# Context projections by a seven-product scheme over pairs of row tiles, in three passes over the rows

### What does this kernel compute?

```python
k1 = ctx @ wk_ctx1            # then rms-normalised per head of 128, scaled, kept transposed
v1 = ctx @ wv_ctx1
k2, v2 = split(ctx @ Wkv2.T)  # k2 -> where(k2 > 0, k2 + 1, exp(k2)), then kv2 = k2.T @ [v2, 1] per head of 32
k3, v3 = split(ctx @ wkv3.T + bkv3)  # k3 kept transposed
```

### What was edited?

The five products a tile become three passes over the rows, with k1 and v1, then k2 and v2, then k3 and v3. The unit of a pass is a pair of tiles (12 units a pass, 36 in all). In the first unit of a pass the four products of 2 tiles by 2 weights are made directly, in 16 calls. In every other unit the 2 x 2 blocks (two tiles by two halves of the 512 input columns, times two halves by two weights) are multiplied by Strassen's scheme in Winograd's form: seven products of two calls each, 14 calls with 512 columns. Four sums of context blocks are made by GpSimd for each unit, four sums of weight blocks by VectorE once a pass, and the seven products are put together by VectorE, with one copy by ScalarE. k3 is now made by rows too, so it is turned by transposes as k1 is. A unit uses four banks, alternating with the other four. The context is loaded once in each pass, per unit, into three buffers; keys and values are stored per tile; the ternary chunks are spread over the units by their number. The second key half of a unit can't be multiplied before VectorE has taken the first key half out of the same bank.

```diff
@@ -389,306 +401,607 @@
...
-            wk1, wv1 = R.get(KT * D, kt=KT, e=D), R.get(KT * D, kt=KT, e=D)
-            wkv2, wkv3 = R.get(2 * KT * D, kt=KT, e=2 * D), R.get(2 * KT * D, kt=KT, e=2 * D)
+            w0, w1 = R.get(2 * KT * D, kt=KT, e=2 * D), R.get(2 * KT * D, kt=KT, e=2 * D)
+            turned = R.get(8 * D, m=4, kt=2, e=D)
...
+            NU = 3 * UNITS
+            finished = {(3 * b + 2) // 2 + UNITS: b for b in range(NB)}
+            quantized = {UNITS + 1 + 5 * w + r: (w, r) for w in range(2) for r in range(KT + 1)}
+
+            def tiles(n):
+                return [divmod(2 * (n % UNITS) + j, NS) for j in range(2)]
+
+            def plain(n):
+                return n % UNITS == 0
+
+            def kind(n):
+                return n // UNITS
...
+                def load(n):
+                    (b, s), (b1, s1) = tiles(n)
+                    if b == b1:
+                        sp.dma_start(cT[:, n % 3], io.ctxT[:, b, :, s * SP:(s + 2) * SP]
+                                     ).then_inc(sem(f"context_cT{n % 3}"), 16)
+                    else:
+                        for j, (b, s) in enumerate(tiles(n)):
+                            sp.dma_start(cT[:, n % 3, :, j * SP:(j + 1) * SP], io.ctxT[:, b, :, s * SP:(s + 1) * SP]
+                                         ).then_inc(sem(f"context_cT{n % 3}"), 16)
...
+                    if kind(n) == 0:
+                        if n == 0:
+                            pe.wait_ge(sem("context_small"), 16 * 7)
+                        vector.wait(pe, n, "v1" if plain(n) else "kn0")
+                    else:
+                        vector.wait(pe, n, "v1" if plain(n) else "w")
+                    src = two[0 if kind(n) == 0 else n % 2]
+                    transposes(pe, [(v[:, g * SP:(g + 1) * SP], src[:, g * P:(g + 1) * P]) for g in range(NG)], ident
+                               ).then_inc(made.sem, 1)
+                    if kind(n) == 0:
+                        vector.wait(pe, n, "kn1")
+                    else:
+                        vector.wait(pe, n, "k1")
+                    src = two[1] if kind(n) == 0 else c21
+                    transposes(pe, [(k[:, g * SP:(g + 1) * SP], src[:, g * P:(g + 1) * P]) for g in range(NG)], ident
+                               ).then_inc(made.sem, 1)
...
+                for n in range(NU):
+                    w = w1 if kind(n) == 1 else w0
+                    at = cT[:, n % 3]
+                    b0, b1, b2, b3 = (b[0:SP, :] for b in banks(n))
+                    loaded(pe, n)
+                    if plain(n):
+                        pe.wait_ge(sem(("context_w0", "context_w1", "context_wv")[kind(n)]), (16, 16, 32)[kind(n)])
+                        free(n, 0)
+                        product(pe, b0, [(at[:, kt, 0:SP], w[:, kt, 0:D]) for kt in range(KT)]).then_inc(made.sem, 1)
+                        if n == 0:
+                            pe.wait_ge(sem("context_wv"), 16)
+                        free(n, 1)
+                        product(pe, b1, [(at[:, kt, 0:SP], w[:, kt, D:2 * D]) for kt in range(KT)]).then_inc(made.sem, 1)
+                        close(n - 1)
+                        free(n, 2)
+                        product(pe, b2, [(at[:, kt, SP:], w[:, kt, 0:D]) for kt in range(KT)]).then_inc(made.sem, 1)
+                        free(n, 3)
+                        product(pe, b3, [(at[:, kt, SP:], w[:, kt, D:2 * D]) for kt in range(KT)]).then_inc(made.sem, 1)
+                        continue
+                    s1, s2, s3, s4 = (sums[:, n % 2, m] for m in range(4))
+                    t1, t2, t3, t4 = (turned[:, m] for m in range(4))
+                    free(n, 0)
+                    product(pe, b0, [(at[:, i, 0:SP], w[:, i, 0:D]) for i in range(2)]).then_inc(made.sem, 1)
+                    free(n, 1)
+                    product(pe, b1, [(at[:, 2 + i, 0:SP], w[:, 2 + i, 0:D]) for i in range(2)]).then_inc(made.sem, 1)
+                    pe.wait_ge(sem("context_sums"), n - kind(n))
+                    pe.wait_ge(sem("context_turned"), kind(n) + 1)
+                    free(n, 2)
+                    product(pe, b2, [(s2[:, i], t2[:, i]) for i in range(2)]).then_inc(made.sem, 1)
+                    free(n, 3)
+                    product(pe, b3, [(s3[:, i], t3[:, i]) for i in range(2)]).then_inc(made.sem, 1)
+                    scalar.wait(pe, n, "p1")
+                    product(pe, b0, [(s1[:, i], t1[:, i]) for i in range(2)]).then_inc(made.sem, 1)
+                    close(n - 1)
+                    vector.wait(pe, n, "k0")
+                    product(pe, b1, [(at[:, 2 + i, SP:], t4[:, i]) for i in range(2)]).then_inc(made.sem, 1)
+                    vector.wait(pe, n, "u2")
+                    product(pe, b2, [(s4[:, i], w[:, 2 + i, D:2 * D]) for i in range(2)]).then_inc(made.sem, 1)
+                close(NU - 1)
...
+                for n in range(NU):
+                    if not plain(n):
+                        made.wait(act, n, "m1")
+                        vector.wait(act, n - 1, "k1")
+                        act.copy(u3, banks(n)[0][0:SP, :]).then_inc(scalar.sem, 1)
+                    if kind(n) == 0:
+                        vector.wait(act, n, "k0")
+                        if n:
+                            vector.wait(act, n - 1, "ss1")
...
+                def turn_weights(n):
+                    w = w1 if kind(n) == 1 else w0
+                    t1, t2, t3, t4 = (turned[:, m] for m in range(4))
+                    dve.wait_ge(sem(("context_wv", "context_w1", "context_wv")[kind(n)]), (16, 16, 32)[kind(n)])
+                    if n == 0:
+                        dve.wait_ge(sem("context_w0"), 16)
+                    else:
+                        made.wait(dve, n - 1, "k1")
+                    b11, b12, b21, b22 = w[:, 0:2, 0:D], w[:, 0:2, D:], w[:, 2:4, 0:D], w[:, 2:4, D:]
+                    link(dve.tensor_tensor(t1, b12, b11, ALU.subtract))
+                    link(dve.tensor_tensor(t2, b22, t1, ALU.subtract))
+                    dve.tensor_tensor(t3, b22, b12, ALU.subtract)
+                    dve.tensor_tensor(t4, b21, t2, ALU.subtract).then_inc(sem("context_turned"), 1)
+
...
+                def first_key(n):
+                    if n:
+                        late = "v1" if plain(n - 1) else "v0"
+                        vector.wait(dve, n - 1, ("kn1", "fk1", late)[kind(n - 1)])
+                    made.wait(dve, n, "k0")
+                    if kind(n) == 2:
+                        dst = two[n % 2]
+                        if n >= 2 * UNITS + 2:
+                            made.wait(dve, n - 2, "T0")
+                    else:
+                        dst = c11
+                    b0, b1, _, _ = (b[0:SP, :] for b in banks(n))
+                    if plain(n):
+                        ins = dve.tensor_copy(dst, b0)
+                    else:
+                        scalar.wait(dve, n, "p1")
+                        ins = dve.tensor_tensor(dst, b1, u3, ALU.add)
+                    ins.then_inc(vector.sem, 1)
+
...
+                def second_key(n):
+                    made.wait(dve, n, "k1")
+                    if kind(n) == 2 and not plain(n):
+                        made.wait(dve, n - 1, "T1")
+                    _, b1, b2, _ = (b[0:SP, :] for b in banks(n))
+                    ins = dve.tensor_copy(c21, b2) if plain(n) else dve.tensor_tensor(c21, b1, u3, ALU.add)
+                    ins.then_inc(vector.sem, 1)
...
+                def squares(n, j):
+                    scalar.wait(dve, n, f"sq{j}")
+                    dve.tensor_reduce(ss[:, j], one[j].rearrange("p (g e) -> p g e", g=NG), AX, ALU.add
+                                      ).then_inc(vector.sem, 1)
+
+                def normalize(n, j):
+                    dve.wait_ge(sem("context_norms"), 2 * n + j + 1)
+                    if n:
+                        made.wait(dve, n - 1, f"T{j}")
+                    src = c21 if j else c11
+                    dve.tensor_tensor(two[j].rearrange("p (g e) -> p g e", g=NG), src.rearrange("p (g e) -> p g e", g=NG),
+                                      rk[:, j].unsqueeze(2).to_broadcast([SP, NG, P]), ALU.mult).then_inc(vector.sem, 1)
+
...
+                def inside(n):
+
+                    m, r = divmod(n, 5)
+                    if plain(n):
+                        turn_weights(n)
+                    if r == 2 and m < 6:
+                        dve.wait_ge(sem("context_abs"), 4 * (m + 1))
+                        dve.tensor_reduce(wtot[:, m, 0:1], wsum[:, m, :], AX, ALU.add).then_inc(sem("context_sum"), 1)
+                    if r in (3, 4) and m < 6:
+                        ternary(dve, link, m, 2 * r - 6)
+                    if r == 0 and 1 <= m <= 6:
+                        ternary(dve, link, m - 1, 4)
+                    if n in (6, 11):
+                        greatest(dve, link, n == 11)
+                    if n == 33:
+                        dve.wait_ge(sem("spline_inputs"), 16 * 4)
```

(192 more changed lines are left out.)

523 lines of the change are left out of this document (274 added, 249 removed).

### Where does the old version spend its time?

How to read it: one execution, slowest core, us unless ns; L and a number is a source line. 1 busy time by engine, 2 the same in 40 slices (tenths; PEclk the granted TensorE clock), 3 DMA queues, 4 the chain that set the end, 5 groups by cost and what they waited for, 6 DMA issues and landing times.

```text
span 2084.4 us, 28604 instructions
## 1 busy us (share of the span) xinstructions
PE 1999.5 (96%) x10472; PEld 1144.6 (55%) x10472; DVE 1149.7 (55%) x2593; ACT 826.1 (40%) x1734; POOL 188.2 (9%) x464
## 2 busy tenths in 40 slices
PE   8999999999899998999999999999889989989999
PEld 3444444544566543555555555566544456657665
DVE  1325455259222384676665668678656569873321
ACT  1333233321111163555545556455532246653331
POOL 0011110100000021111110111111010000000000
PEclk9999999999999999999999999999989989999999
DMA  6354433642552151111111122140000232210000
GB/s 240 140 222 185 173 144 120 229 156 95 174 196 66 52 207 45 49 53 43 48 43 48 43 85 78 40 126 19 16 20 16 95 127 98 98 60 6 11 11 16
DMA packets 64797, 192.47 MB, mean 92 GB/s; under 512 B 11475, under 2 KB 29907, under 8 KB 58944
## 3 DMA queue, kind: packets, MB, share of 16 engines
q1 hardware_dynamic: 62931, 152.90, 21.5%
q0 software_dynamic: 1728, 37.75, 4.7%
HBM read 124.61 MB, written 49.50 MB: 84 GB/s over the span
## 4 chain that ended last, share of the span: by engine, by line
PE 85%; DVE 9%; DMA 2%; issue 2%; ACT 2%; SPq 1%; POOL 0%; DVEq 0%; ACTq 0%
PE psum L120 59%; PE psum L113 9%; PE psum L2800 5%; PE psum L1729 5%; PE psum L1685 5%; PE psum L2606 2%; PE psum L1174 1%; DVE R L1350 1%; DMA d_kv<-WK 1%; DVE small L2679 1%; DVE R L1349 1%; DMA R<-in_wkv 1%; DVE WK L2685 0%; DMA WK<-in_ctx 0%; SPq L439 0%
## 5 line engine op out<-in xcount | busy, mean ns | idle before, releaser
L120 PE MATMUL psum<-R,WK 128*125 128x512 f32 (+11 forms) x2534 | 905.9, 506 | 21.7 <-DMA WK<-in_ctxT 7.5
L120 PEld LDWEIGHTS psum<-R,WK 128*125 128x125 f32 (+4 forms) x2534 | 413.5, 171 | 422.5 <-issue 342.3
L113 PE MATMUL psum<-small,WK 112*125 112x112 f32 (+5 forms) x2032 | 277.9, 267 | 33.5 <-DVE WK L1869 6.3
L113 PEld LDWEIGHTS psum<-small,WK 112*125 112x125 f32 (+5 forms) x2032 | 222.7, 154 | 136.5 <-issue 77.8
L120 PE MATMUL psum<-WK,R 128*32 128x128 f32 (+3 forms) x1752 | 201.1, 357 | 4.1 <-ACT WK L2637 1.9
L120 PE MATMUL psum<-R 128*128 128x112 f32 (+4 forms) x832 | 145.3, 324 | 12.6 <-DVE R L2069 11.0
L120 PEld LDWEIGHTS psum<-WK,R 128*32 128x32 f32 (+3 forms) x1752 | 109.4, 136 | 68.3 <-issue 22.7
L120 PEld LDWEIGHTS psum<-R 128*128 128x128 f32 (+2 forms) x832 | 100.3, 178 | 58.7 <-issue 40.0
L120 PE MATMUL psum<-X,WK 128*112 128x375 f32 (+1 forms) x512 | 126.5, 369 | 0.1
L120 PEld LDWEIGHTS psum<-X,WK 128*112 128x112 f32 x512 | 86.3, 176 | 72.5 <-issue 36.4
L1795 ACT ACTIVATE WK<-psum,small 112x487 f32<-112x487 f32 x128 | 97.0, 758 | 73.0 <-DVE small L1887 63.3
(11 more groups left out here) (245 smaller groups left out, 2253.3 us busy)
## 6 DMA issues: line engine op xcount, KB each, us to landing
R<-in_wf POOLq DMA_DIRECT2D x6, 4096.0 KB, 13.7
d_w<-R POOLq DMA_DIRECT2D x6, 2048.0 KB, 19.5
R<-d_w SPq DMA_DIRECT2D x6, 2048.0 KB, 10.1
WK<-in_ctxT SPq DMA_DIRECT2D x16, 750.0 KB, 6.2
d_v<-WK SPq DMA_DIRECT2D x16, 750.0 KB
R<-in_wq SPq DMA_DIRECT2D x7, 1024.0 KB, 9.2
R<-in_wo SPq DMA_DIRECT2D x6, 1024.0 KB, 15.9
d_k<-X SPq DMA_DIRECT2D x8, 750.0 KB, 5.0
```

Of the source, the lines that this page charges most:

```text
L113: ins = pe.transpose(dst, src, idn[0:k, 0:k])
L120: ins = pe.matmul(dst, lhs, rhs, start=k == 0, stop=k == len(pairs) - 1)
```

### What were the times without the change?

| | before |
|---|---|
| median of 3 runs | 2098.51 us (2086.41 to 2098.76) |
| the profiled execution | 2086.25 us, span 2084.4 us |
| TensorE busy over the span | 1999.5 us (96%) |
| VectorE busy over the span | 1149.7 us (55%) |
| ScalarE busy over the span | 826.1 us (40%) |
| GpSimd busy over the span | 188.2 us (9%) |
| chain that ended last, TensorE's share | 85% |
| granted TensorE clock, mean | 0.985 |

### What was predicted before the run?

The context stage, the first 530 us or so, was taken as bound by TensorE. It gets 42 us shorter there, less 10 to 15 us of waits on VectorE: net gain about 29 us, 2070 us, range 2048 to 2102 us.

### Faster or slower?

New time over old: 1.0248, so slower.

| | before | after |
|---|---|---|
| median | 2098.32 us (4 runs) | 2145.94 us (4 runs, 2143.34 to 2147.42) |
| the profiled execution | 2086.25 us, span 2084.4 us | 2145.89 us, span 2144.1 us |
| TensorE, VectorE, GpSimd busy over the span | 1999.5, 1149.7, 188.2 us | 1977.9, 1323.7, 350.4 us |
| layer 0's attention begins on TensorE (its first group of 72 matmuls) | 530.99 us | 600.31 us |
| from there to the end | 1553.4 us | 1543.8 us |

The changed kernel is slower: the medians differ by 47.6 us, and the ratio over the runs is 1.0248, 95% interval 1.0209 to 1.0287. The kernel before runs at two levels, some 2084 us and some 2097 to 2102 us (three of its four runs here are at the upper one, the profiled one at the lower), so a ratio against it can shift by over half a per cent from one group of runs to the next, and the stages are compared by the traces.

The account below looks back on a forecast made before the run.

Parts of the forecast that it names:

- The mechanism of the gain: Context stage: bound by TensorE, so matmul time taken away shortens the kernel as long as the other engines keep up.
- TensorE alone gets 42 us shorter: Context stage: matmuls go from 501 us to 445 us, with 14 us of added transposes for k3.
- the step that failed: First pass: VectorE needs 7.6 us a unit plus about 2 us waiting for the norms.
- VectorE's backlog leaves 10 to 15 us of waits over two passes: First two passes: the two bank sets' slack covers some of VectorE's backlog, leaving TensorE 10 to 15 us of waits.
- The load itself: Context stage: VectorE has 418 us of work in about 500 us, with recombination some 240 us in place of 83 us.
- Nothing is lost in the third pass: Third pass: no TensorE waits left, as VectorE has spare time there.
- The strongest way to the other side: First two passes: VectorE's chain paces units at 16 to 17 us, costing 65 us, about 2121 us; slower by over 1% 0.12.
- The frame of three passes: Context stage: turning k3 adds 96 transposes, 14 us.
- Loads of the context off the path: Context stage: loading the context three times is not on the path, as loads run two units ahead.

Follow-up runs that it names:

- little beside the products: Changed kernel without reductions, with ternary chunks of 64 columns, two fills for the early polynomial work and each key tile stored as one block: 2065.1 us, ratio 0.9887.

### Why was the prediction wrong?

The forecast was 2070 us, faster by 28 us; the kernel took 2145.94 us, slower by 47.6 us between the medians (ratio 1.0248). The mechanism of the gain was right, and the main reason for the loss was not in the sum.

**The main cause** is that the change put work behind seven sums over the partitions on GpSimd, and that TensorE and VectorE wait for this work. With these sums (reductions) left out, 50.0 us of the 69.3 us by which the context stage grew are gone. They serve the thresholds of quantized weights and stand in the kernel before too. One shows 0.4 to 0.9 us of work, but in the first pass of the changed kernel it holds GpSimd for 13.7 us (63.4 to 77.1 us in the trace) to 16.9 us (105.3 to 122.2 us), and in the third for 19.4 us (467.5 to 486.8 us). The Trainium skill, "GPSIMD Engine Reference", section 2.1 Instruction dispatch, says that the first call to a freshly loaded kernel pays about 6 us with no instruction in the profile; the gaps of 6.4 us ahead of one reduction and 6.9 us behind it agree in size. But here a gap of 6.9 to 9.0 us stands behind every one of the seven and not only the first, and the trace doesn't show what fills it. The change put new work behind the reductions in GpSimd's program order: the block sums, which TensorE waits for at the third product of every seven-product unit, and the norms, of which two are now needed within a unit of 13 us, where the kernel before needed one within a tile of over 17 us. TensorE waited 31.5 us for block sums and 32.1 us for VectorE's reading of the first key, and VectorE 61 us for norms and thresholds, against 33.6 us for norms in the kernel before. With the seven reductions left out the stage was 50.0 us shorter (600.3 to 550.3 us), and the kernel took 2101.86 us, 1.0087 of the time before. By the lengths of the passes the three in the second, where GpSimd was waiting for VectorE's sum when each came, cost 2.7 us of it, and the other four 47.5 us. With the block sums made for two units only and the reductions kept, the stage was only 23.8 us shorter, and VectorE still waited 55.0 us for norms and thresholds: that speaks for the reductions hurting through these as well.

Point by point:

- **TensorE alone gets 42 us shorter: right.** At the pitches of the traces (0.43 us for 512 columns, 0.316 us for 375, 0.107 us a transpose) the stage's matmul time falls by 45 us. The second pass took 155.9 us with the reductions and most ternary work out, against 175.0 us with four direct products in every unit; the difference of 19.1 us is the 11 units x 4 instructions that the scheme saves. With the polynomial work out as well and keys stored in whole blocks, the kernel took 2065.1 us, 0.9887 of the time before.
- **GpSimd: the step that failed.** The prediction counted its work as waits for norms of about 2 us a unit, and left out both the block sums in its queue and the reductions. The sign was there: in the kernel before, GpSimd is idle for 6.9 to 8.3 us behind each reduction with no releaser named. TensorE had not waited for it there. What the runs showed in place of those 2 us a unit: TensorE waited 31.5 us for block sums directly, in single waits of up to 11.6 us, VectorE up to 12.8 us for one norm, and the reductions cost 50.0 us.
- **VectorE's backlog leaves 10 to 15 us of waits over two passes: mis-sized, and partly for the wrong reason.** Cutting the ternary chunks shortened the stage by 20.6 us, and by 14.8 us once the reductions were gone. Another 18.2 us came from leaving out 13.9 us of polynomial work, which had been put into the second unit of the first pass (TensorE stopped 9.0 us there), together with storing keys in whole blocks. The load itself was well sized: 412.6 us of VectorE work against 418 forecast. But only the first pass had no room: it took 226.9 us, 18.9 us a unit, where TensorE's pace is 12.9 us; the second took 165.4 us in all.
- **Nothing is lost in the third pass: wrong.** It took 194.2 us against 175.4 us with little beside the products: one wait of 11.6 us for block sums behind a reduction, and 8.3 us for ScalarE, which waited for key stores on their way to memory. Which part of the 18.2 us above belongs to these stores and which to the polynomial work was not run apart; by pass it is 15.2 us in the first and 4.9 us in the third.
- **The clock was not in the sum.** TensorE was idle 84.2 us more in the stage, and behind its stops its granted clock was lower: 0.86 in 20 to 200 us, a mix of its two levels of 1.2 and 2.4 GHz, against 1.00 before. Behind a stop of 9.0 us, 28 instructions took 14.64 us in place of 12.18 us. One 512-column instruction cost 0.466 us on average in place of 0.436. So of the 45 us saved only 14.9 us show as less busy time.
- **The strongest way to the other side was named with its time, 2121 us,** as VectorE's chain pacing two passes at 16 to 17 us a unit. It happened in the first pass only, at a worse pace, and the reductions were its largest part: 34.2 of the some 70 us by which the pass exceeds TensorE's pace.
- **The frame of three passes was counted at nothing but the transposes.** With all products made directly in the same three passes the stage took 585.2 us, 54.2 us more than before, of which some 12 us are more matmul time by the pitches above. The seven-product scheme has 132 instructions fewer than that, some 57 us, and its stage was 15.1 us longer still: with the block sums and the recombination in, some 72 us were lost again.
- **Loads of the context off the path: right.** After the first load TensorE waited for none.

The sum of the stage: 45 us less matmul time, 84.2 us more idle time, and some 30 us of slower matmuls (14.9 us less busy where 45 were due) make the 69.3 us by which it grew. Behind it 9.6 us came back, 6.5 us of them in the first 36 us: in 20 to 40 us after the stage TensorE issued 109 matmuls at a clock of 1.00, where the kernel before issued 75 at 0.83 and waited 4.8 us for the load of a context tile.

About 37 us above TensorE's bare time remain where reductions, most ternary work and the polynomial work are out and keys are stored in whole blocks (517.4 us against some 480, an estimate from the pitches above, the first load of 8 us and some 12 us of other matmuls). The trace shows waits behind the quantizing (4.6 and 3.5 us; a key store had a part in the first), a key store (6.0 us) and the last unit (about 9 us), and a lower clock after such waits; these weren't taken apart by runs.

### What carries over to other kernels?

Fewer matmuls shorten a TensorE-bound stage only if what now stands between them, in every queue, keeps within the shorter unit: for each helper engine write down the longest single item in its program order, not its busy share. Read a gap without a releaser around a rare instruction as part of its cost, and keep such an item out of a queue that TensorE waits on directly. Side work that is free while it hides behind 17 us of products isn't free once the same engines must answer within each unit of 13 us.

### What did the hardware show beyond that?

- A sum over the partitions with 0.4 us of visible work took 13.7 us of GpSimd between other operations, 6.4 us of it ahead and 6.9 us behind, and up to 19.4 us elsewhere in the same trace. Where GpSimd had to wait for its input anyway, the part ahead was hidden: one ran 0.1 us after VectorE's sum was there.
- GpSimd and VectorE slow each other. A block sum of 128x250 took 0.63 us while VectorE stood still and up to 2.67 us beside VectorE's ternary work; the ternary comparison took 1218 ns in the kernel before, 1516 ns with the block sums and 1350 ns with these made for two units only, and the scaling by the norms 692, 838 and 711 ns. For VectorE that is an estimated 15 us more work in the stage (24 pairs of comparisons, 298 and 197 ns longer, and 24 scalings, 146 ns longer). The Trainium skill, "GPSIMD Engine Reference", section 1 Specifications, says that the SBUF interfaces are shared and that VectorE contends in its 2-port modes or with two SBUF inputs; the scaling, with two SBUF inputs, agrees, while additions that read one operand from PSUM stayed at 683 to 687 ns.
- The same instructions in a late stage ran at a granted clock of 0.90 over 100 us in seven traces and 0.74 in that of the kernel with block sums for two units only, with some 24% fewer matmuls done in that time than in the changed kernel. Of the 23.8 us won in the first stage 6.2 us were left in the total. The cause isn't shown; the stretch itself has to be compared.
